# Attention stage: the experts' weights are split during image 2 instead of image 1, and the 16 scatters of an image are dealt out differently over its iterations

## The chip, the cores and the metric

The kernel runs on one core of a Trainium2 chip. The metric is the device time of one execution in microseconds (us). Engines are named as in the profile: PE (TensorE), PEld (its weight loads), DVE (VectorE), ACT (ScalarE), POOL (GpSimd), SP (SyncE).

## What is computed

The input is 16 images of 128 channels by 32 x 32 pixels. Three parts follow each other:

```
x = x + conv_attention(group_norm(x))     # multi-query attention, keys and values from strided depthwise convolutions
t = tokens(x)                             # (16, 1024, 128)
t = t + causal_attention(layer_norm(t))   # 1024 x 1024 scores per image, exp(W - max) * tril, normalised
t = t + experts(layer_norm(t))            # router, best 2 of 8 experts, silu(w1 x) * (w3 x), then w2
```

The change lies in the second part. Besides attention that part routes each token: for both choices of a token it finds the expert, the gate and a row number in a DRAM buffer `routed`, and it scatters the normalised token row to that row. The third part reads `routed` tile by tile.

## The kernel before, in words

There are three stages, one after the other: `conv_attention`, `attention_and_routing` (line 985 on) and `expert_tiles`. The changed stage runs from about 749 to 1393 us of the profiled execution.

In it every engine has a hand-written order: `period(b, slot)` for image b, and in each period eight iterations i = 0 to 7, one for each tile of 128 query rows. `over_image_pairs` (L970) calls the periods: b = 0 to 3 are written out, b = 4 to 13 are a loop over pairs, and b = 14 to 18 are written out again. Within a period the work of several images is interleaved:

- PE: for tile i of image b `scores` (L1624, four matmuls of 512 columns into one of two score banks), for tile i-2 `turn` (L1634, i-1 transposes of the masked exponentials), for tile i-3 `values` (L1649). In between stand preparations that share three PSUM work banks in turn ("v" values, "e" and "g" for the next image's scores, "x" transposes of image b+2, "r" and "l" router inputs and logits, "c" counts).
- DVE: `add` (tile i-3), `mask` (L1306, tile i-1), `tile_max` (L1300, tile i), and the routing arithmetic of images b-1 and b-2.
- ACT: the exponentials of tile i (L1497), the copies of turned tiles (L1509) and of the work banks (L1492), and the normalised rows: `token_norm` at i = 0 and 1, `route_norm` at i = 4 and 5.
- POOL: first the multiplication of the diagonal block of tile i-1 by a triangle (L1226); it waits for DVE's `mask`, and PE's `turn` of the same tile one iteration later waits for it (`diag_done`). After it come, in the same in-order queue, the late scatters of image b-3, two small powers (L1231 at i = 7, L1234 at i = 3), `split_low` in one period, and the early scatters of image b-2.

`scatters` (L1212) issues one indirect DMA (L1215) for a tile and choice; an image has 8 tiles x 2 choices = 16 of them, and the two tables at L964 and L965 say in which iteration each is issued. Early scatters run in period image+2, late ones in period image+3; the early group waits for the gates and the targets from DVE (L1247).

The experts' weights w1 and w3 are loaded by SP at the start of the stage (L1169, L1710). They are split into a rounded high part and a rest: in one period, `SPLIT_IMAGE`, ACT copies the high parts of expert i at the end of iteration i (`split_high`, L1513, two copies of 128 x 341; the one at i = 0 waits for all five loads), and POOL subtracts them in iteration i (`split_low`, L1205, two subtractions). Only the third stage uses the result.

Of the kernel before, what the change touches and what calls it, by code (L numbers as in the profile page):

```python
# [960 lines left out]
STATS_AT, MEANS_AT, SHIFT_AT = 6, 7, 0  # L961
ROUTE_MEANS_AT, ROUTE_SHIFT_AT = 3, 4
READY = 2
SCATTERS_AT = {5: (0, 1, 2), 6: (3, 4, 5), 7: (6,)}  # L964
LATE_SCATTERS_AT = {0: (7, 8), 1: (9, 10, 11), 2: (12, 13, 14), 3: (15,)}  # L965
SPLIT_IMAGE = 1
TABLE_IMAGES = 5


# [14 lines left out]
def attention_and_routing(nc, X, ident, table, routed, out, tokens, experts):  # L984
# [9 lines left out]
    with ExitStack() as ctx:  # L994
# [129 lines left out]
        def has(b):  # L1124

            return not isinstance(b, int) or 0 <= b < NB
# [33 lines left out]
        with nc.Block() as block:  # L1160
# [21 lines left out]
            def _(pool):  # L1182
# [16 lines left out]
                def fill_dummies():  # L1199
                    pool.wait_ge(casts, 1)  # L1200
                    for d in range(DUMMIES):
                        first = GROUPS * REGION + d * P
                        pool.dma_start(routed[first:first + P, :], pad[:, GROUPS + d, :]).then_inc(scattered[d % 2], 16)

                def split_low(e):  # L1205

                    for n, (w, high) in enumerate(experts.parts):
                        pool.wait_ge(w_high, 2 * e + n + 1)
                        whole = experts.of(w, e)
                        pool.tensor_tensor(whole, whole.bitcast(F32), experts.of(high, e).bitcast(F32), ALU.subtract)  # L1210

                def scatters(slot, which):  # L1212
                    for n in which:
                        t, k = n // TOP, n % TOP
                        pool.indirect_dma_start(  # L1215
                            out=routed,
                            out_offset=bass.IndirectOffsetOnAxis(ap=target_idx[:, slot, t, k:k + 1], axis=0),
                            in_=rows[:, slot, t, :], in_offset=None).then_inc(scattered[slot], 16)

                def period(b, slot):  # L1220
                    for i in range(TT):
                        image, _, j = tile(b, slot, i - 1)
                        if has(image):
                            pool.wait_ge(masked, image * TT + j + 1)
                            block_ = probs[:, j % 2, j * P:(j + 1) * P]
                            pool.tensor_tensor(block_, block_, tril[:], ALU.mult).then_inc(diag_done, 1)  # L1226
                        if i in LATE_SCATTERS_AT and has(b - 3):
                            scatters(1 - slot, LATE_SCATTERS_AT[i])
                        if i == MEANS_AT and has(b + 2):
# [11 lines left out]
                        if at(b, i) == (0, 6):  # L1241
                            fill_dummies()
                        if isinstance(b, int) and b == SPLIT_IMAGE:
                            split_low(i)
                        if i in SCATTERS_AT and has(b - 2):
                            if i == min(SCATTERS_AT):
                                pool.wait_ge(gates_ready, b - 1)  # L1247
# [3 lines left out]
                                pool.tensor_tensor(waited[:], nothing[:], nothing[:], ALU.add).then_inc(carried, 1)  # L1251
                            scatters(slot, SCATTERS_AT[i])

# [219 lines left out]
            def _(act):  # L1473
# [39 lines left out]
                def split_high(e):  # L1513

                    if e == 0:
                        act.wait_ge(experts.loaded, experts.LOADED)
                    for w, high in experts.parts:
                        act.activation(experts.of(high, e), experts.of(w, e).bitcast(F32), ACT.Copy).then_inc(w_high, 1)

                def token_norm(n, h):  # L1520
                    if h == 0:
                        act.wait_ge(ve_ready, 2 * (n - READY + 1))
                        act.activation(act_waited[:], ident[:, 0:1], ACT.Copy)
                    for t in range(TT // 2 * h, TT // 2 * (h + 1)):
                        last = act.activation(e_tok[:, t, :], XT[:, n, t, :], ACT.Identity,
                                              scale=ln_rs[:, t:t + 1], bias=ln_shift[:, t:t + 1])
                    last.then_inc(e_ready, 1)
# [17 lines left out]
                def period(b, slot):  # L1545
                    for i in range(TT):
# [18 lines left out]
                        if i == SHIFT_AT and has(b + 1) and not at(b + 1, i) == (READY - 1, i):  # L1565
                            token_norm(b + 1, 0)
                        if isinstance(b, int) and b == SPLIT_IMAGE:
                            split_high(i)
# [432 lines left out]
```

## Time and profile before

| | us |
|---|---|
| median of 3 runs | 1976.08 (1974.42 to 1978.5) |
| the profiled execution: its time | 1987.65 |
| the profiled execution: its span | 1985.8 |
| mean granted clock of PE, share of full | 0.974 |
| PE busy, share of the span | 92% |
| POOL busy, share of the span | 68% |

The durations used below come from the profiled execution, which is 11.6 us slower than the median of the timed runs. Windows are given in us from the start of the span. Matmul ends are modelled, so an idle time ahead of a matmul is somewhat too short.

### The profile page before, as it was taken

How to read it: one execution, taken by the hardware profiler on the slowest of the kernel's cores; microseconds unless marked ns; L12 is line 12 of the kernel's file. 1: busy time of each engine (PE TensorE's matmuls, PEld its weight loads, DVE VectorE, ACT ScalarE, POOL GpSimd, SP SyncE). 2: the span in 40 equal slices, each digit the busy share in tenths (PEclk: the TensorE clock that was granted, in tenths of full speed). 3: DMA queues.
4: the chain of work that ended last, by engine and by line, in shares of the span. 5: the costliest groups of instructions: out<-in, count | busy, mean ns of one | idle time of the engine just before them, and what ended most of it. 6: DMA issues, size and time to landing. Idle time of an engine off the chain costs nothing. (4 is left out here: it accounts for less than half of the span.)

```text
span 1985.8 us, 45704 instructions
## 1 busy us (share of the span) xinstructions
PE 1830.2 (92%) x11956; PEld 1387.7 (70%) x11956; DVE 1298.8 (65%) x3522; ACT 1074.3 (54%) x2480; POOL 1355.8 (68%) x1623
## 2 busy tenths in 40 slices
PE   3999999999999988999999999971899999999997
PEld 2666665666656645677676676651899999999997
DVE  3777777777777765788887888764444444444443
ACT  0555555555555554666656665631455555555553
POOL 1766767676677743466566566666688888888887
PEclk8999999999999999999999999995899999999999
DMA  6333333232332302111111111112344444444443
GB/s 212 88 77 78 74 79 79 68 81 67 80 81 69 80 18 96 54 42 53 38 44 54 37 43 52 41 56 67 54 64 65 65 63 66 62 64 65 64 66 48
DMA packets 175424, 131.92 MB, mean 66 GB/s; under 512 B 33437, under 2 KB 164933, under 8 KB 175301
## 3 DMA queue, kind: packets, MB, share of 16 engines
q0 software_dynamic: 55808, 52.50, 16.5%
q1 hardware_dynamic: 118341, 77.16, 14.7%
q8 instruction: 87, 1.43, 0.3%
q10 hardware_dynamic: 1152, 0.54, 0.1%
q14 instruction: 36, 0.29, 0.0%
HBM read 31.47 MB, written 46.71 MB: 39 GB/s over the span
## 5 line engine op out<-in xcount | busy, mean ns | idle before, releaser
L1821 POOL DMA_INDIRECT out<-f_y,f_rows x272 | 425.4, 1564 | 45.5 <-POOL f_waited L1819 41.7
L497 DVE TENSOR_REDUCE neg_max<-s_bank 128x2 f32<-128x512 f32 x512 | 328.4, 683 | 63.9 <-PE s_bank L792 61.4
L1884 DVE SCALAR_TENSOR_TENSOR f_hidden<-f_silu,f_rows,f_h_bank 128x341 f32<-128x341 f32 x272 | 155.3, 571 | 305.0 <-ACT f_silu L1853 272.9
L626 ACT ACTIVATE probsT<-st_bank 128x512 f32<-128x512 f32 x512 | 277.1, 596 | 71.3 <-PE st_bank L810 71.1
L1215 POOL DMA_INDIRECT routed<-a_rows,a_target_idx x256 | 253.0, 988 | 65.7 <-issue 65.5
L380 POOL TENSOR_TENSOR odd_sums<-probsT 128x512 f32<-128x512 f32 x128 | 162.2, 1275 | 126.4 <-ACT probsT L626 76.5
L1630 PE MATMUL a_score_bank<-t_eT,t_gT 128*128 128x512 f32 x512 | 240.8, 593 | 1.2 <-DVE a_val L1260 1.2
L1932 PE MATMUL f_y_bank<-w,f_hiddenT 114*128 (+1 forms) x1632 | 230.2, 277 | 1.3 <-ACT f_hiddenT L1845 1.3
L1845 ACT ACTIVATE f_hiddenT<-f_hT_bank 114x384 f32<-114x384 f32 x272 | 133.9, 492 | 142.1 <-PE f_hT_bank L1923 83.6
L1932 PEld LDWEIGHTS f_y_bank<-w,f_hiddenT 114*128 114x128 f32 (+1 forms) x1632 | 203.1, 191 | 8.3 <-issue 1.8
L1913 PE MATMUL f_h_bank<-w_high,f_xT_high 128*128 x544 | 195.9, 363 | 0.0
L810 PE MATMUL st_bank<-q_stack,k_stack 98*128 98x512 f32 x512 | 194.2, 460 | 1.2 <-ACT probsT L626 1.2
L792 PE MATMUL s_bank<-k_stack,q_stack 96*128 96x256 f32 x1024 | 182.2, 296 | 13.5 <-DVE neg_max L497 7.4
L792 PEld LDWEIGHTS s_bank<-k_stack,q_stack 96*128 96x128 f32 x1024 | 159.4, 193 | 46.4 <-DVE neg_max L497 21.5
L1853 ACT ACTIVATE f_silu<-f_h_bank 128x341 f32<-128x341 f32 x272 | 124.3, 457 | 123.3 <-PE f_h_bank L1916 121.3
L1303 DVE TENSOR_REDUCE a_row_neg_max<-a_score_bank 128x1 f32<-128x1024 f32 x128 | 156.6, 1223 | 44.9 <-PE a_score_bank L1630 24.4
L1913 PE MATMUL f_h_bank<-w,f_xT_high 128*128 x544 | 173.0, 320 | 0.0
L1655 PEld LDWEIGHTS a_sum_bank<-a_val,a_causal_probsT 128*128 128x128 f32 x1152 | 141.8, 192 | 25.9 <-issue 15.6
L1655 PE MATMUL a_sum_bank<-a_val,a_causal_probsT 128*128 128x129 f32 x1152 | 153.5, 278 | 4.6 <-ACT a_causal_probsT L1509 3.5
L810 PEld LDWEIGHTS st_bank<-q_stack,k_stack 98*128 98x128 f32 x512 | 84.2, 191 | 100.1 <-ACT probsT L626 55.9
L366 POOL DMA_DIRECT2D q_stack<-q_low x256 | 138.0, 544 | 4.0 <-issue 4.0
L1497 ACT ACTIVATE a_causal_probs<-a_score_bank,a_row_neg_max 128x128 f32<-128x128 f32 (+7 forms) x128 | 94.7, 740 | 80.4 <-DVE a_row_neg_max L1303 55.2
(228 smaller groups left out, 3721.1 us busy)
## 6 DMA issues: line engine op xcount, KB each, us to landing
q_stack<-q_high SPq DMA_DIRECT2D x512, 64.0 KB, 2.1
f_rows<-routed SPq DMA_DIRECT2D x272, 66.0 KB
q_stack<-q_low POOLq DMA_DIRECT2D x256, 64.0 KB, 2.3
out<-X SPq DMA_DIRECT2D x16, 512.0 KB
X<-in_x SPq DMA_DIRECT2D x1, 6144.0 KB, 21.7
out<-f_y,f_rows POOLq DMA_INDIRECT x272
q_stack<-max_rows SPq DMA_DIRECT2D x256, 4.0 KB
routed<-a_rows,a_target_idx POOLq DMA_INDIRECT x256
```

The lines of the kernel that those rows point to most:

```text
L380: pool.tensor_tensor(key_sum(i // 2, CHUNKS_PER_PAIR * (i % 2) + c), probsT[:, i % 4, c, 0, :], probsT[:, i % 4, c, 1, :], ALU.add).then_i ...
L497: dve.tensor_reduce(neg_max[:, i % 2, CT * j:CT * (j + 1)], s_bank[h % 2][:], AX_X, ALU.max, negate=True).then_inc(max_ready, 1)
L626: act.activation(probsT[:, i % 4, c, lt, :], st_bank[lt][:], ACT.Exp).then_inc(exp_done, 1)
L792: last = pe.matmul(s_bank[h % 2][:, t, :], q_stack[0:STACK, h, t * P:(t + 1) * P], k_stack[0:STACK, slot, :], start=(t == 0), stop=(t == C ...
L810: pe.matmul(st_bank[lt][:], k_stack[:, slot, lt * P:(lt + 1) * P], q_stack[:, h:h + 2, :].rearrange("p h c -> p (h c)"), start=True, stop= ...
L1215: pool.indirect_dma_start(out=routed, out_offset=bass.IndirectOffsetOnAxis(ap=target_idx[:, slot, t, k:k + 1], axis=0), in_=rows[:, slot, ...
L1303: dve.tensor_reduce(neg_max[:, i % 2:i % 2 + 1], s_bank[i % 2][:], AX_X, ALU.max, negate=True).then_inc(max_ready, 1)
L1630: last = pe.matmul(s_bank[i % 2][:, 512 * h:512 * (h + 1)], gT[:, slot, i * P:(i + 1) * P], eT[:, slot, 512 * h:512 * (h + 1)], start=True ...
L1655: last = pe.matmul(o_bank[:], probsT[:, i % 2, t, :], val[:, slot, t, :], start=(t == 0), stop=(t == i))
L1821: pool.indirect_dma_start(out=out, out_offset=bass.IndirectOffsetOnAxis(ap=rows[:, i, TOKEN:TOKEN + 1].bitcast(I32), axis=0), in_=y[:, i, ...
L1913: pe.matmul(bank[:, 0:PADDED], xT_high[:, n % (2 * AHEAD), :], parts[part][:, of_expert], start=(part == 0), stop=False, skip_group_check= ...
L1932: last = pe.matmul(y_bank[:], hiddenT[0:m, n % 2, j, :], w2[0:m, bass.ds(e, 1), j, :], start=(j == 0), stop=(j == CHUNKS - 1))
```

## The change

Three constants change and nothing else. The pairs of subtractions and copies of the weights move from period 1 to period 2. Of the 16 scatters, 7 were early (3, 3, 1 in iterations 5, 6, 7) and 9 late (2, 3, 3, 1 in iterations 0 to 3); now 6 are early (2, 3, 1) and 10 late (3, 4, 2, 1).

```diff
-SCATTERS_AT = {5: (0, 1, 2), 6: (3, 4, 5), 7: (6,)}
-LATE_SCATTERS_AT = {0: (7, 8), 1: (9, 10, 11), 2: (12, 13, 14), 3: (15,)}
-SPLIT_IMAGE = 1
+SCATTERS_AT = {5: (0, 1), 6: (2, 3, 4), 7: (5,)}
+LATE_SCATTERS_AT = {0: (6, 7, 8), 1: (9, 10, 11, 12), 2: (13, 14), 3: (15,)}
+SPLIT_IMAGE = 2
```

## Rows read from the trace of the kernel before

**Rows 1.** The page: span, and busy time of each engine
```profile
span 1985.8 us, 45704 instructions
PE 1830.2 (92%) x11956; PEld 1387.7 (70%) x11956; DVE 1298.8 (65%) x3522; ACT 1074.3 (54%) x2480; POOL 1355.8 (68%) x1623
```
**Rows 2.** Windows of periods 1, 2, 3 and 6: length, busy by engine, PE clock, DMA
```profile
779.30:823.80 44.50, 36.49 (x202) 26.25 (x202) 25.34 (x78) 28.01 (x65) 21.09 (x28) 0.92 0.18 52
823.80:858.40 34.60, 34.17 (x208) 24.79 (x207) 29.47 (x102) 22.57 (x51) 14.11 (x19) 1.00 0.10 28
858.40:894.40 36.00, 34.80 (x212) 25.24 (x211) 29.62 (x103) 22.47 (x51) 23.11 (x28) 1.00 0.14 46
...
967.00:1003.40 36.40, 34.88 (x211) 25.16 (x211) 29.63 (x103) 22.69 (x51) 23.04 (x28) 1.00 0.14 45
```
**Rows 3.** Timeline of ACT in period 1: start, duration, instruction, idle before and releaser
```profile
788.72 0.87 ACT L1518 ACTIVATE w_high<-w 128x341 fp32r<-128x341 f32 x2 [6.15 <-DMA w<-in_w2T]
```
**Rows 4.** Timeline of PE in period 1
```profile
790.12 2.08 PE L1620 MATMUL a_work_bank<-t_wvT,t_eT 128*128 128x128 f32 x8 [6.25 <-ACT a_causal_probsT L1509]
791.99 2.49 PE L1655 MATMUL a_sum_bank<-a_val,a_causal_probsT 128*128 128x129 f32 x16
...
801.41 0.33 PE L1645 MATMUL a_work_bank<-ident,a_causal_probs 128*128 128x128 f32 x1 [0.69 <-POOL a_causal_probs L1226]
```
**Rows 5.** Instructions on the tile w_high: ns min/median/max, first and last start
```profile
L1518 ACT ACTIVATE w_high<-w x16: 474/489/502, 788.7 to 820.9; 128x341 fp32r<-128x341 f32 x16
L1210 POOL TENSOR_TENSOR w<-w,w_high x16: 896/912/925, 789.3 to 822.7; 128x341 fp32r<-128x341 f32 x16
```
**Rows 6.** Timeline of POOL in period 2, tile 5's diagonal
```profile
850.16 0.47 POOL L1226 TENSOR_TENSOR a_causal_probs<-a_causal_probs,a_tril 128x128 f32<-128x128 f32 x1
```
**Rows 7.** Timeline of PE in period 2, `turn` of tiles 4 and 5
```profile
846.24 0.33 PE L1645 MATMUL a_work_bank<-ident,a_causal_probs 128*128 128x128 f32 x1 [0.43 <-ACT X L1492]
...
850.11 0.90 PE L1645 MATMUL a_work_bank<-ident,a_causal_probs 128*128 128x128 f32 x6
```
**Rows 8.** Timeline of POOL in period 6 (loop), diagonals of tiles 0, 1, 2, 5
```profile
970.93 0.45 POOL L1226 TENSOR_TENSOR a_causal_probs<-a_causal_probs,a_tril 128x128 f32<-128x128 f32 x1 [1.35 <-DVE a_causal_probs L1310]
...
977.07 0.45 POOL L1226 TENSOR_TENSOR a_causal_probs<-a_causal_probs,a_tril 128x128 f32<-128x128 f32 x1 [1.93 <-DVE a_causal_probs L1310]
977.68 1.00 POOL L1215 DMA_INDIRECT routed<-a_rows,a_target_idx  x1 [0.15 <-issue]
...
981.25 0.46 POOL L1226 TENSOR_TENSOR a_causal_probs<-a_causal_probs,a_tril 128x128 f32<-128x128 f32 x1
...
995.09 0.47 POOL L1226 TENSOR_TENSOR a_causal_probs<-a_causal_probs,a_tril 128x128 f32<-128x128 f32 x1
```
**Rows 9.** Timeline of PE in period 6, `turn` of tiles 2 and 5
```profile
980.34 0.38 PE L1645 MATMUL a_work_bank<-ident,a_causal_probs 128*128 128x128 f32 x2
981.76 0.33 PE L1645 MATMUL a_work_bank<-ident,a_causal_probs 128*128 128x128 f32 x1 [1.04 <-issue]
...
995.61 0.33 PE L1645 MATMUL a_work_bank<-ident,a_causal_probs 128*128 128x128 f32 x1 [0.37 <-issue]
```
**Rows 10.** Timeline of DVE in period 6, mask of tile 2 and maximum of tile 4
```profile
978.99 0.55 DVE L1310 SCALAR_TENSOR_TENSOR a_causal_probs<-a_score_bank,a_causal_probs 128x384 f32<-128x384 f32 x1
...
983.85 1.23 DVE L1303 TENSOR_REDUCE a_row_neg_max<-a_score_bank 128x1 f32<-128x1024 f32 x1 [0.41 <-PE a_score_bank L1630]
```
**Rows 11.** Timeline of ACT in period 6, copy of the first "x" bank
```profile
990.01 0.59 ACT L1492 ACTIVATE X<-a_work_bank 128x512 f32 x1
```
**Rows 12.** All scatters by source line: ns min/median/max, first and last start
```profile
L1215 POOL DMA_INDIRECT routed<-a_rows,a_target_idx x256: 957/973/2057, 846.5 to 1386.0; - x128
```
**Rows 13.** Timeline of POOL after the last image's attention (period 16)
```profile
1338.96 0.96 POOL L1215 DMA_INDIRECT routed<-a_rows,a_target_idx  x1 [0.30 <-issue]
1339.95 1.67 POOL L1234 TENSOR_TENSOR a_rt_rs<-a_rt_ve,t_minus_half 128x8 f32<-128x8 f32 x1
```
**Rows 14.** Timeline of DVE in period 16, the shift that needs that power
```profile
1341.65 0.17 DVE L1338 SCALAR_TENSOR_TENSOR a_rt_shift<-a_rt_mv,a_rt_rs 128x8 f32<-128x8 f32 x1 [5.13 <-POOL a_rt_rs L1234]
```

## The prediction

> **What bounds the kernel now.** I read the page first: PE is busy 92% of the span and POOL 68% [rows 1]. That average hides stages with different limits, so I cut the attention stage into its periods, from one row maximum of tile 0 to the next. In the loop a period takes 36.4 us with PE busy 34.88, DVE 29.63, ACT 22.69 and POOL 23.04 [rows 2]: PE sets the pace, and it stands still for some 1.5 us of each period. Two periods differ. Period 1, in which the weights are split, takes 44.5 us. Period 2, which has neither the split nor any late scatter, takes 34.6 us, with PE busy 34.17 of it [rows 2]. So I looked for what holds PE in each of the two.
>
> In period 1, ACT stands before its first copy of weights for 6.15 us, until the last load of w2 has landed [rows 3]; `split_high` of expert 0 waits for all five loads. Behind it in ACT's queue stand the copies of turned tiles, and PE waits 6.25 us for one [rows 4]. The granted clock of the window is 0.92 against 1.00 in the others [rows 2], and just after the gap eight matmuls take 2.08 us: after standing still PE restarts at the lower of its two levels (1.2 GHz). The gap costs more than its own length.
>
> In a loop period PE has two listed waits, both in `turn`, both at the last transpose, which needs the diagonal block from POOL: 1.04 us for tile 2 and 0.37 us for tile 5 [rows 9]. The trace calls both "issue". But POOL finishes tile 2's diagonal at 981.25 + 0.46 = 981.71, PE goes on at 981.76, and DVE had finished its mask at 978.99 + 0.55 = 979.54 [rows 8 to 10]. POOL was late because the three scatters of iteration 2 stand ahead of the diagonal. It is the same for tile 5 behind the three scatters of iteration 5.
>
> **The change part by part.**
> *Scatters at iteration 2: three to two.* A scatter is 0.97 us, and with the 0.30 us between two of them a slot is 1.3 us [rows 12, 13]. With two, the diagonal of tile 2 starts at 981.25 - 1.3 = 979.95, after DVE's mask (979.54), and ends at 980.4. Transposes follow each other at 0.11 us (six take 0.90 in [rows 7], one alone 0.33: 0.57 / 5), so PE wants it at 980.34 + 0.22 = 980.56. The wait goes whole, and in starts it is 981.76 - 980.56 = 1.2 us.
>
> *What is late next.* Not all of that stays. The second part of `turn` of tile 4 needs a work bank that ACT frees by its first copy of "x", done at 990.01 + 0.59 = 990.6 [rows 11]. That copy follows the exponentials of tile 4, and these DVE's maximum of tile 4, which now waits only 0.41 us for PE [rows 10]. DVE and with it ACT can move up by some 0.5 us, no more. Period 2 shows the same place as a wait of 0.43 us on ACT [rows 7]. I keep 0.5 of the 1.2.
>
> *Scatters at iteration 5: three to two.* The diagonal of tile 5 moves from 995.09 to about 993.8. PE's wait, 0.37 as listed and some 0.5 in starts, goes. Gain 0.5; nothing between here and the end of the period is short of it.
>
> *Scatters at iterations 0 and 1: two to three and three to four.* They stand ahead of the diagonals of tiles 0 and 1. POOL idles 1.35 us before the one and 1.93 us before the other, waiting for DVE [rows 8]. One more slot of 1.3 us fits into each. I cost it at nothing; the cover left is 0.05 and 0.6 us. PE does not stand waiting for tile 0's diagonal anywhere in the period. If the cover at tile 1 went, each further us would reach PE. Iterations 6, 7 and 3 keep their counts.
>
> [...]
>
> Together a loop period gains 0.5 + 0.5 = 1.0 us. Bounds: 0.4 (only the second wait, as listed) and 36.4 - 34.6 = 1.8 (a period without late scatters [rows 2]). I take 1.0 because the ACT wait of rows 7 is still there at 34.6. Late scatters stand in periods 3 to 15, 13 of them: -13 us, bounds -5 and -23.
>
> *Period 1 without the split.* Nothing waits for the loads: they landed at 788.7 [rows 3] and ACT asks for them now after 824. The period becomes like period 2, less some routing: 34.6 to 35. Gain at least the 6.25 of PE's wait, at most 44.5 - 34.6 = 9.9. I take 9.6, near the upper end, since the masks' waits (0.69 for one [rows 4]) and the lower clock go too.
>
> *Period 2 with the split.* ACT gets 16 copies of 0.49 us, 7.8 us, onto 22.57; POOL 16 subtractions of 0.91 us, 14.6 us, onto 14.11 [rows 2, 5]. Neither fills the 34.6 us. But each pair of subtractions, 1.8 us, stands ahead of a diagonal and itself waits for ACT's copies. Tiles 1 and 2: about 0.5 and 0.7, as 0.69 in period 1. The copy at iteration 4 delays ACT where PE waits for it already [rows 7]: 0.9. Tile 5's diagonal comes just in time today (850.16 for a `turn` that starts at 850.11 [rows 6, 7]); the pair adds 1.8, ACT's lateness about 1.8, one scatter fewer takes off 1.3: 2.3. Tile 6, behind three scatters and a pair: 0.7. Tile 7, behind the power, a pair and a scatter: 1.1. Sum 6.2 us. Bounds: 1.5 (all but the two nearest waits covered) and 12 (two thirds of the added POOL and ACT time exposed).
>
> *The end of the stage.* After the last diagonal POOL issues image 13's late scatters without a gap, then the power at 1339.95; DVE waits 5.13 us for that power and all of the remaining routing and scatters hang on it [rows 13, 14]. Ten late scatters in place of nine: +1.3 us. The later counts only swap between periods.
>
> *Third stage:* same rows, same weights: 0.
>
> **The sum.** -9.6 + 6.2 - 13 + 1.3 = -15.1 us. Against the profiled execution's own 1987.65 that is 1972.5; against the median of the runs, 1976.08, it is 1961. The profiled execution stands 11.6 us above that median, so I carry the difference over, not the total.
>
> **Rivals.**
> *A. The wait moves.* PE's waits in the loop are closed, but DVE and ACT follow so closely that each period gets back what it loses, at tile 4's bank or at tile 1's mask. For: the 0.43 us on ACT in [rows 7]; DVE at 29.63 of 36.4. Against: period 2 did run in 34.6. Then only -9.6 + 6.2 + 1.3 = -2.1 is left: 1974. Chance 0.10.
>
> *B. Iteration 1 gets too full (slower).* Four scatters and tile 0's diagonal stand ahead of tile 1's diagonal. If a slot there took over 1.3 + 0.6 / 4 = 1.45 us, PE would wait; at 1.9 us it would wait 1.8 us and lose 0.8 per period beyond the gain. 13 x 0.8 - 2.1 = +8: 1984. It decides against the change from a slot of about 1.75 us on. Against it: medians of 0.97 us. [...] Chance 0.05.
>
> *C. The split hits image 2 harder,* since mask, subtractions, power and scatters share one queue there: 12 in place of 6.2, so 1967. Chance 0.10.
>
> *D. The stall of period 1 isn't removed* because something else (the values' bank, the tokens' norm) waits there for as long. Then the split in image 2 comes on top: +6.2 - 1.5 (the few waits of the split) - 13 + 1.3, about 1969. Nothing in ACT's row points to another releaser. Chance 0.03.
>
> **How the numbers follow.** The forecast has 0.72; A 0.10, B 0.05, C 0.10, D 0.03. About 0.2% (4 us) is what a measurement of this kernel can tell from no change. The forecast, C and D lie below 1972; A lies within; B above. I move a little of the forecast's weight to the middle for the bounds of the loop term: faster 0.84, same 0.10, slower 0.06. The range takes in the loop term from -5 to -21 and image 2's from 3 to 12 us: 1952 to 1971.
>
> **What would show it.** Right: the window of period 1 near 35 us at clock 1.00, with no wait of ACT for a load; period 2 near 41 us, with PE waits on POOL's diagonals at tiles 2, 5 and 7; loop periods near 35.4, without the 1.04 and the 0.37 in `turn`, and a wait on ACT's "x" copy that has grown; POOL's idle before tile 1's diagonal down to about 0.6; ten late scatters before the power in period 16. Wrong: loop periods still at 36 or more, a new PE wait at `turn` of tile 1, or a period 2 above 45.

## The result, and the profile after

The changed kernel takes 1969.21 us (median of 8 runs, 1967.47 to 1971.43), the kernel before in the same comparison 1977.29 (8 runs, 1972.32 to 1982.37). The ratio is 0.9959, 95% interval 0.9949 to 0.9970: 8.1 us less. Forecast was 1961, some 15 to 16 us less. The sign was right; the time lies inside the range, but the gain is half of what was forecast.

The first thing to see is that the two profiled executions differ by more than the timed runs do. The page of the changed kernel:

```profile
span 1969.2 us, 45704 instructions
PE 1829.0 (93%) x11956; PEld 1388.1 (70%) x11956; DVE 1297.8 (66%) x3522; ACT 1071.4 (54%) x2480; POOL 1352.7 (69%) x1623
```

Its span is 16.6 us below the 1985.8 of [rows 1], twice the timed difference. The windows of the same four periods (columns as in [rows 2]):

```profile
780.10:814.90 34.80, 34.01 (x202) 24.71 (x201) 24.82 (x77) 22.08 (x49) 7.35 (x12) 1.00 0.23 67
814.90:854.00 39.10, 35.76 (x209) 25.02 (x208) 30.88 (x103) 28.38 (x67) 24.45 (x30) 1.00 0.08 23
854.00:891.10 37.10, 34.97 (x211) 25.21 (x211) 29.95 (x103) 22.80 (x51) 25.28 (x31) 1.00 0.14 44
961.00:996.00 35.00, 34.58 (x211) 25.25 (x211) 29.48 (x103) 22.54 (x51) 22.96 (x28) 1.00 0.15 47
```

Against [rows 2], period 1 fell from 44.5 to 34.8 us with the clock back at 1.00, period 2 rose from 34.6 to 39.1, period 3 from 36.0 to 37.1, and a loop period fell from 36.4 to 35.0. Stage time (defined below) fell by 19.8 us, from 641.4 to 621.6, and the rest of the span took 3.2 more. Between these two profiles the total of the priced steps comes out better than priced. So the open question was not where the gain of this profile went, but why the timed runs show half of it.

The cost of the split in image 2 shows in PE's timeline of the changed kernel, all of its listed waits in periods 2 and 3:

```profile
829.53 0.33 PE L1645 MATMUL a_work_bank<-ident,a_causal_probs 128*128 128x128 f32 x1 [0.68 <-POOL a_causal_probs L1226]
839.17 0.33 PE L1645 MATMUL a_work_bank<-ident,a_causal_probs 128*128 128x128 f32 x1 [0.42 <-ACT X L1492]
845.88 0.33 PE L1645 MATMUL a_work_bank<-ident,a_causal_probs 128*128 128x128 f32 x1 [1.88 <-POOL a_causal_probs L1226]
856.93 0.33 PE L1645 MATMUL a_work_bank<-ident,a_causal_probs 128*128 128x128 f32 x1 [0.74 <-POOL a_causal_probs L1226]
866.56 0.33 PE L1645 MATMUL a_work_bank<-ident,a_causal_probs 128*128 128x128 f32 x1 [0.97 <-POOL a_causal_probs L1226]
878.91 0.33 PE L1645 MATMUL a_work_bank<-ident,a_causal_probs 128*128 128x128 f32 x1 [0.42 <-ACT X L1492]
```

In order of time these are the diagonals of tile 2, then ACT's "x" copy at tile 4, then the diagonals of tiles 5 and 7, and in period 3 that of tile 1, and tile 4's "x" copy again. The prediction named these places, but for the wait at tile 1 in period 3. There the four scatters of iteration 1 start late, because POOL still works off the backlog of period 2.

### The profile page after: what moved, and what is told of

Read it like the earlier page. It is cut to its first block and busy times, and to the rows that moved or that the text cites. A ratio compares the mean times of both kernels' runs of the same rounds, so it can differ in the third digit from the quotient of the medians.

```text
span 1969.2 us, 45704 instructions
## 1 busy us (share of the span) xinstructions
PE 1829.0 (93%) x11956; PEld 1388.1 (70%) x11956; DVE 1297.8 (66%) x3522; ACT 1071.4 (54%) x2480; POOL 1352.7 (69%) x1623
## 3 DMA queue, kind: packets, MB, share of 16 engines
q0 software_dynamic: 55808, 52.50, 16.6%
```

## The experiments

The first four kernels ran on one chip with common runs of the kernel before, and so did the next four and the last four. Stage times below run from the first row maximum of image 0 to POOL's first instruction of the third stage, so that neither neighbour stage enters.

**e1: the kernel before, profiled again.** No edit.

> The kernel before, unchanged, profiled beside the others. The two profiles so far differ by 16.6 us of span, the timed medians by only 8.1 us. Theory 1 (the first profile of before was an unusually slow execution, the part that was slow is not the loop): loop periods 36.3 us again, but the first or third stage some 8 us shorter. Theory 2 (the loop of before has more than one rhythm from execution to execution): loop periods below 36 us, near 35.6, and the span near 1976. Theory 3 (the profile is as before): span 1984 to 1987, loop periods 36.3, and the timed runs are faster for a reason that no profile shows. Ratio 1.000 within 0.002.

Measured: ratio 0.9997 (0.9984 to 1.0011); span 1974.6, against 1985.8 in the first profile. A loop period is 35.24 us. Windows of periods 2, 3 and 6:

```profile
825.90:860.50 34.60, 34.18 (x207) 24.81 (x207) 29.48 (x102) 22.54 (x51) 14.12 (x19) 1.00 0.09 28
860.50:895.60 35.10, 34.68 (x212) 25.22 (x211) 29.54 (x102) 22.54 (x51) 23.08 (x28) 1.00 0.15 47
966.10:1001.40 35.30, 34.77 (x212) 25.21 (x212) 29.56 (x103) 22.56 (x51) 23.01 (x28) 1.00 0.15 46
```

Theory 2 holds: the same program has more than one rhythm. What differs is at iteration 2. In e1, DVE's add of tile 7 comes right behind the matmuls it waits for; then POOL's diagonals of tiles 1 and 2 and PE's `turn` of tiles 2, 4 and 5 follow, all in the loop period that starts at 966.1:

```profile
973.74 0.16 DVE L1318 TENSOR_SCALAR a_row_eps<-a_sum_bank 128x1 f32<-128x1 f32 x1 [0.19 <-PE a_sum_bank L1655]
```
```profile
975.01 0.45 POOL L1226 TENSOR_TENSOR a_causal_probs<-a_causal_probs,a_tril 128x128 f32<-128x128 f32 x1 [0.85 <-DVE a_causal_probs L1310]
...
979.19 0.46 POOL L1226 TENSOR_TENSOR a_causal_probs<-a_causal_probs,a_tril 128x128 f32<-128x128 f32 x1
```
```profile
979.27 0.76 PE L1645 MATMUL a_work_bank<-ident,a_causal_probs 128*128 128x128 f32 x3
...
988.92 0.33 PE L1645 MATMUL a_work_bank<-ident,a_causal_probs 128*128 128x128 f32 x1 [0.42 <-ACT X L1492]
...
992.80 1.09 PE L1645 MATMUL a_work_bank<-ident,a_causal_probs 128*128 128x128 f32 x6
```

In the first profile the same add waited 1.40 us in period 6, and 1.05 to 1.41 us in every period from 3 on but one, the one that began at 1076.1. Three rows of the first profile show it (adds of tile 7 in the periods that began at 967.0 and 1076.1, and PE's wait at tile 2 in the latter):

```profile
975.79 0.16 DVE L1318 TENSOR_SCALAR a_row_eps<-a_sum_bank 128x1 f32<-128x1 f32 x1 [1.40 <-PE a_sum_bank L1655]
...
1083.71 0.16 DVE L1318 TENSOR_SCALAR a_row_eps<-a_sum_bank 128x1 f32<-128x1 f32 x1 [0.26 <-PE a_sum_bank L1655]
```
```profile
1089.86 0.33 PE L1645 MATMUL a_work_bank<-ident,a_causal_probs 128*128 128x128 f32 x1 [0.23 <-POOL a_causal_probs L1226]
```

Where the add came in time, PE waited 0.23 us at tile 2, not 1.04. That period still took 36.07 us, because two other steps of it are late by comparison with e1, by 0.9 and 2.1 us (DVE's add of tile 0 and ACT's copy of the counts):

```profile
1091.74 0.16 DVE L1318 TENSOR_SCALAR a_row_eps<-a_sum_bank 128x1 f32<-128x1 f32 x1 [0.61 <-remote]
```
```profile
1090.99 0.29 ACT L1492 ACTIVATE a_counts<-a_work_bank 128x144 f32<-128x144 f32 x1 [2.69 <-remote]
```

So the length of that period alone would not have shown what the lateness costs; the waits do. The chain is: add of tile 7, mask of tile 1, diagonal of tile 1, three scatters, diagonal of tile 2. Each late step passes its 1.1 us on. The idle time of 1.93 us ahead of tile 1's diagonal in [rows 8] was this lateness too; it is 0.85 in e1. And PE's wait of 0.42 us for ACT's "x" copy at tile 4 is there already.

**e2, e3, e4: the two parts alone, and both.**

```diff
# e2
-SPLIT_IMAGE = 1
+SPLIT_IMAGE = 2
# e3
-SCATTERS_AT = {5: (0, 1, 2), 6: (3, 4, 5), 7: (6,)}
-LATE_SCATTERS_AT = {0: (7, 8), 1: (9, 10, 11), 2: (12, 13, 14), 3: (15,)}
+SCATTERS_AT = {5: (0, 1), 6: (2, 3, 4), 7: (5,)}
+LATE_SCATTERS_AT = {0: (6, 7, 8), 1: (9, 10, 11, 12), 2: (13, 14), 3: (15,)}
# e4: e2 and e3 together, the changed kernel
```

> SPLIT_IMAGE = 2 alone, scatters as before. From the profile of after: period 1 shrinks from 44.5 to 34.8 (-9.7), period 2 grows from 34.7 to about 39 and period 3 by about 1. With three scatters instead of two at iteration 5 of period 2 tile 5's diagonal is another 1.3 us late, so period 2 near 40. Sum -9.7 + 5.5 + 1 = -3 us: 1974, ratio 0.9985. Rival (the split costs nothing in image 2): -9.7, 1967.5, ratio 0.995. Rival (it costs all it saves): 1977, ratio 1.000.

> The new deal of the scatters alone, SPLIT_IMAGE = 1. If the loop period falls from 36.3 to 35.0 in every execution, 13 x 1.3 = -17, plus 1.3 at the end of the stage: near 1961, ratio 0.992. If the loop of before is often faster than its first profile shows (theory 2 of the first run), the gain is what remains of 8.1 after the split's 4: near 1972, ratio 0.9975. In its profile: periods 35.0, no wait of PE in turn of tiles 2 and 5, PE wait in period 1 still 6.3 us.

> The changed kernel once more, on the same chip as the three above. Ratio 0.996 as measured; loop periods 34.97, periods 1, 2 and 3 at 34.9, 39.0 and 37.1. If the effects of the two parts add, its difference from before is the sum of those of e2 and e3 within 1 us.

| | ratio to before (95%) | stage, us | loop period, us |
|---|---|---|---|
| e1 before | 0.9997 (0.9984 to 1.0011) | 629.8 | 35.24 |
| e2 split only | 0.9982 (0.9970 to 0.9995) | 625.0 | 35.24 |
| e3 scatters only | 0.9973 (0.9961 to 0.9984) | 625.1 | 34.98 |
| e4 both | 0.9964 (0.9951 to 0.9977) | 621.8 | 34.98 |

(The loop period is the distance of two row maxima of tile 0; the windows are rounded to 0.1.) The parts give 4.8 and 4.7 us of stage time; both give 8.0, 1.5 less than the sum. The first three periods show where the 1.5 comes from. Periods 1 to 3 of e3, then of e2, then periods 2 and 3 of e4 and its last row maximum of tile 0 to the end of the stage:

```profile
780.80:825.50 44.70, 36.73 (x202) 26.49 (x201) 25.25 (x77) 27.98 (x65) 21.00 (x28) 0.92 0.18 52
825.50:860.10 34.60, 34.17 (x209) 24.90 (x208) 29.52 (x103) 22.54 (x51) 13.15 (x18) 1.00 0.09 26
860.10:895.00 34.90, 34.47 (x212) 25.20 (x211) 29.57 (x102) 22.54 (x51) 22.99 (x28) 1.00 0.15 47
```
```profile
779.20:814.10 34.90, 34.10 (x202) 24.81 (x201) 24.85 (x78) 22.10 (x49) 7.38 (x12) 1.00 0.23 67
814.10:854.40 40.30, 35.67 (x208) 24.92 (x207) 30.86 (x103) 28.40 (x67) 25.45 (x31) 1.00 0.08 24
854.40:890.40 36.00, 34.83 (x211) 25.14 (x211) 29.86 (x102) 22.71 (x51) 25.45 (x31) 1.00 0.15 46
```
```profile
816.10:855.10 39.00, 35.62 (x207) 24.88 (x207) 30.82 (x102) 28.41 (x67) 24.42 (x30) 1.00 0.08 23
855.10:892.20 37.10, 34.96 (x212) 25.20 (x211) 29.95 (x102) 22.88 (x51) 25.34 (x31) 1.00 0.14 44
1276.70:1374.90 98.20, 41.16 (x265) 32.05 (x263) 53.47 (x178) 23.30 (x54) 65.39 (x71) 0.71 0.20 62
```

By the distances of the row maxima, the split in image 2 costs 5.7 us in period 2 and 1.0 in period 3 with the old deal (e2 against e1), and 4.5 and 2.1 with the new one (e4 against e3): 6.6 in all either way. PE's wait for tile 5's diagonal in period 2 is 3.15 us in e2 and 1.88 in e4, one scatter apart; the fourth scatter of iteration 1 takes 0.97 of this back at tile 1 of period 3, a wait that e2 doesn't have.

```profile
846.27 0.33 PE L1645 MATMUL a_work_bank<-ident,a_causal_probs 128*128 128x128 f32 x1 [3.15 <-POOL a_causal_probs L1226]
```

Moving the split saves what period 1 loses to the loads, and that varies from execution to execution: period 1 of the kernel before took 44.5, 46.2 and 43.1 us in its three profiles. In e1 the loads are not the reason: PE waits only 0.25 us longer than in the first profile (6.50 against 6.25), but then it stays at the lower clock for longer (granted clock of the window 0.89 against 0.92). The 16 matmuls behind the gap take 3.65 us, where [rows 4] has 2.49:

```profile
792.58 3.65 PE L1655 MATMUL a_sum_bank<-a_val,a_causal_probsT 128*128 128x129 f32 x16
```

e3, which leaves the split in image 1, has 44.8 us there. No scatter is issued in period 1, so its 4.7 us hold 1.5 us that its edit did not make, and this is the 1.5 us by which the sum is too large; without it the parts add. The deal of the scatters gives 0.26 us per loop period, not 1.0: of e3's two alternatives the second is met.

**e5 and e6: which of the moves counts.**

```diff
# e5
-SCATTERS_AT = {5: (0, 1, 2), 6: (3, 4, 5), 7: (6,)}
+SCATTERS_AT = {5: (0, 1), 6: (2, 3, 4), 7: (5, 6)}
# e6
-LATE_SCATTERS_AT = {0: (7, 8), 1: (9, 10, 11), 2: (12, 13, 14), 3: (15,)}
+LATE_SCATTERS_AT = {0: (7, 8, 9), 1: (10, 11, 12), 2: (13, 14), 3: (15,)}
```

> Only the scatters of iteration 5 go from three to two (early 2, 3, 2), late ones and the split as before. In the profile of the kernel before taken beside e2 to e4 PE loses some 0.2 to 0.3 us per period at turn of tile 5, and tile 2's wait is hidden by the wait for ACT's x copy at tile 4. Theory (the gain of the new deal in a normal execution is tile 5's wait alone): loop periods 34.97 to 35.0 as with the whole deal, total 13 x 0.26 = -3.4 us, no extra scatter at the stage's end: 1973, ratio 0.9983. Rival (it is tile 2's wait): loop periods 35.24, ratio 1.000.

> Only the scatters of iteration 2 go from three to two (late 3, 3, 2, 1), early ones and the split as before. Theory as for the run above: loop periods 35.24, no gain, ratio 1.000. Rival (tile 2's wait, the larger one in the prediction, is what counts): loop periods near 35.0 or below, ratio 0.998. In the prediction's terms it should have given 0.5 us per period, 6.5 us.

e5: ratio 0.9984 (0.9974 to 0.9993), loop period 34.98, as with the whole deal. e6: ratio 0.9994 (0.9985 to 1.0003), loop period 35.14, so 0.1 where none was expected. Moving one scatter away from iteration 5 gives all that the new deal gives per period in such an execution. This rests on the loop periods; the timed ratios of e5, e6 and e3 overlap and can't rank them. e5 shows the price of the tenth late scatter too. From the last row maximum of tile 0 to the end of the stage it takes 97.0 us, e3 98.3:

```profile
1277.10:1374.10 97.00, 41.13 (x265) 32.05 (x263) 53.46 (x178) 23.30 (x54) 64.47 (x71) 0.71 0.20 62
```
```profile
1279.50:1377.80 98.30, 41.16 (x265) 32.05 (x263) 53.45 (x178) 23.30 (x54) 65.40 (x71) 0.71 0.20 62
```

**e7 and e8: the lateness put back.** e7 is the kernel before, e8 is e3, both with five statistics of a constant tile more (the tile `late_st` takes the results, and nobody reads them). Excerpt:

```diff
                     dve.wait_ge(o_full, n)
+                    if i == TT - 1:
+                        for k in range(5):
+                            dve.bn_stats(late_st[:, k, :], ident[:])
                     dve.tensor_scalar(row_eps[:], o_bank[:, P:], ATTN_EPS, None, ALU.add).then_inc(eps_added, 1)
```

> The kernel before with five extra statistics of DVE (about 1.05 us) ahead of the add of tile 7, once per period. They imitate what the first profile of before showed and the later one doesn't: the add of tile 7 starting 1.1 us late. Output unchanged. Theory (the 1.04 us wait at tile 2 and the 36.3 us period come from that lateness passing through mask of tile 1 and the three scatters of iteration 2): loop periods 36.1 to 36.4, wait of PE at turn of tile 2 about 1 us, total +12 to +14 us: 1989, ratio 1.0065. Rival (something else made that execution slow): the delay is covered, loop periods below 35.5, ratio under 1.002.

> The new deal of the scatters (split in image 1) with the same 1.05 us of extra DVE work ahead of the add of tile 7. If two scatters at iteration 2 leave room for the lateness, the loop period stays at 35.0 to 35.3, total near 1973, some 15 us under the run above: then the new deal is worth 1.0 to 1.3 us per period wherever the lateness occurs, as the prediction had it. If four scatters at iteration 1 and the DVE chain pass the delay on anyway, the period is 36 and the difference between the two under 4 us.

e7: ratio 1.0080 (1.0067 to 1.0093), 1992.2 us. e8: ratio 1.0013 (1.0002 to 1.0024), 1978.8 us. PE's waits in one loop period of e7 at tiles 2 and 5, and in one of e8 at tile 4:

```profile
1019.50 0.33 PE L1649 MATMUL a_work_bank<-ident,a_causal_probs 128*128 128x128 f32 x1 [1.01 <-POOL a_causal_probs L1227]
1033.32 0.33 PE L1649 MATMUL a_work_bank<-ident,a_causal_probs 128*128 128x128 f32 x1 [0.36 <-POOL a_causal_probs L1227]
```
```profile
1022.64 0.33 PE L1649 MATMUL a_work_bank<-ident,a_causal_probs 128*128 128x128 f32 x1 [0.42 <-ACT X L1496]
```

e7 brings back the waits of [rows 9] within 0.03 us (1.01 and 0.36 for 1.04 and 0.37). e8 has neither. With the add late, the new deal is worth 13.4 us in the medians; with the add in time, 5 us (e3). Most loop periods alternate in both: 35.6 and 37.6 us in e7, 34.9 and 36.7 in e8. The longer ones have an extra of their own (last section), and the difference between the kernels is 0.8 to 0.9 us in either kind; it is 1.2 us in periods 4 and 13, where no alternation shows. The expected 1973 for e8 was missed by 6 us; its four longer periods make about 7. A DVE step made late is thus enough to make the first profile's waits. (There ACT's copy of the turned tile 1 was late as well, which these two kernels don't imitate.) What made it late in that one execution is another question, and these two runs don't answer it.

**e9 to e11: a better place for the split.** `SPLIT_FROM = 11` lets expert 0 be split in iteration 3 of period 1 and expert 7 in iteration 2 of period 2: after the loads have landed, and before image 0's early scatters.

```diff
-SPLIT_IMAGE = 2
+SPLIT_FROM = 11
...
-                        if isinstance(b, int) and b == SPLIT_IMAGE:
-                            split_low(i)
+                        if isinstance(b, int) and 0 <= TT * b + i - SPLIT_FROM < EXPERTS:
+                            split_low(TT * b + i - SPLIT_FROM)
...
-                        if isinstance(b, int) and b == SPLIT_IMAGE:
-                            split_high(i)
+                        if isinstance(b, int) and 0 <= TT * b + i - SPLIT_FROM < EXPERTS:
+                            split_high(TT * b + i - SPLIT_FROM)
# e10 besides: early 2, 3, 2 and late 2, 4, 2, 1; e11 besides: early 2, 3, 2 and late 2, 3, 3, 1
```

> The changed kernel, with the split spread from iteration 3 of period 1 to iteration 2 of period 2: after the loads have landed (788.7, where iteration 3 of period 1 begins near 793) and before the early scatters of image 0 (iteration 5 of period 2). Theory (the split is dear in image 2 because each pair of subtractions shares POOL's queue with scatters and the power): it costs 1.7 us in period 1 and 1 in period 2, and period 3 is back at 35.0: 2.7 instead of the 4.2 + 2.1 us that periods 2 and 3 show after the change. 3.6 us less than the changed kernel: 1965.7, ratio 0.9945. Rival (it costs the same wherever it stands): no difference from the changed kernel, ratio 0.9964.

> As the run above, with one scatter moved back to the early group: early 2, 3, 2, late 2, 4, 2, 1. Nine late scatters instead of ten stand ahead of the power after the last image: 1.3 us less, loop periods 34.97. 1964.4, ratio 0.994. If the extra scatter at iteration 7 delays tile 7's diagonal or token_norm, the loop grows by over 0.1 us per period and the gain is gone.

> As the run above, with the late scatters as before the change (2, 3, 3, 1), so that only iteration 5 is lightened. In a normal execution the wait at tile 2 is hidden by ACT's x copy, so loop periods 34.98 and the same time as the run above within 1 us, ratio 0.994. If iteration 2's third scatter counts, 1 to 2 us more.

| | ratio to before (95%) | median, us | stage, us |
|---|---|---|---|
| e9 | 0.9943 (0.9929 to 0.9958) | 1965.18 | 617.0 |
| e10 | 0.9941 (0.9928 to 0.9954) | 1963.49 | 616.1 |
| e11 | 0.9934 (0.9918 to 0.9950) | 1963.61 | 615.5 |

Periods 1, 2 and 3 of e9:

```profile
780.20:816.10 35.90, 34.31 (x202) 24.78 (x201) 24.95 (x78) 25.70 (x59) 15.82 (x22) 1.00 0.22 65
816.10:851.60 35.50, 34.66 (x207) 24.86 (x206) 29.72 (x102) 24.66 (x57) 18.21 (x24) 1.00 0.09 26
851.60:886.60 35.00, 34.58 (x212) 25.31 (x211) 29.55 (x102) 22.52 (x51) 23.04 (x28) 1.00 0.15 47
```

Together 106.4 us, where e4 takes 34.9 + 39.0 + 37.1 = 111.0. The same 32 instructions of the split cost 4.6 us less, 2.0 in place of 6.6, where no scatter stands beside them in POOL's queue; both small powers stand beside them in either place. All three are faster than the kernel before, clear of noise. Against the changed kernel, which ran on other chips, it is the stage times that show the gain (617.0 to 615.5 against 621.8); the intervals of all three ratios overlap that of the changed kernel (0.9949 to 0.9970). Among themselves the three can't be told apart. e11 has the late scatters of the kernel before: of the new deal it keeps only the two at iteration 5.

**e12: the kernel before, profiled a third time.** No edit.

> One more profile of the kernel before, to see which rhythm it has. The first profile of it had the add of tile 7 late and loop periods of 36.3, the second had not and 35.24. If lateness is the exception, as the timed runs suggest (46 of 48 between 1972 and 1981), loop periods 35.24 and a span of 1970 to 1978.

Loop periods 35.23 us, add of tile 7 in time, one time of 1975.81. The first profile remains the only one of the kernel before in which the add is late. It is also slower, at 1987.65 us, than any of the 83 timed executions of the kernel before in all comparisons (at most 1983.93).

## Why the prediction was wrong in its largest term

*Period 1* was priced at -9.6 us, and between the two first profiles it is -9.6. Between e1 and e4 it is -11.4, since PE stayed at the lower clock for longer in e1. Right, as was the reason: no load wait, clock at 1.00.

*Period 2* was priced at +6.2 us. It is +4.4 there and +1.2 to +2.0 in period 3, 5.6 to 6.4 in all. Of its single terms, tile 2 (0.7) measured 0.68, tile 5 (2.3) measured 1.88 and tile 7 (1.1) measured 0.74. For tiles 1 and 6 (0.5 and 0.7) no wait is listed, and tile 4's (0.9) stayed at the 0.42 it had before. Tile 1 of period 3 (0.97) was missing; I had costed the fourth scatter of iteration 1 at nothing, which holds in nearly all of the loop but not behind the backlog of the split. So the places are right in the main, and that the sum came so near is partly luck.

*The end of the stage* was priced at +1.3 us; e3 against e5 shows 1.3. From e1 to e3 the same stretch grows only from 98.2 to 98.4 us, because period 15 lies in it and loses tile 5's wait there (0.92 us in e1).

*The loop term failed*, -13 us. In an execution like the first profile it was even too small: 36.3 to 34.97, over 1.3 us per period, and e7 against e8 confirms its size at 13.4 us in total. In the other two profiles of the kernel before the loop period is 35.24. From e1 to e3 periods 3 to 14 together lose 3.2 us, and period 15 about 1.1 more: some -4.4, outside even the stated bounds of -5 and -23, which were read from the first profile too. The step that failed is the one that took the 1.04 us at tile 2 for a property of the schedule and kept 0.5 us of it in every period. It hung on an add of DVE that came 1.1 us late. Without that, the diagonal of tile 2 is late by some 0.3 us only, and nearly all of this is hidden at ACT's "x" copy, as the prediction said of half of the wait: moved alone (e6), tile 2's scatter gives 0.1 us per period. What stays is tile 5's part, priced at 0.5 and measured at 0.26 (e5).

The prediction also noted that the profiled execution was 11.6 us slower than the median and carried the difference over all the same. The 11 periods from 4 to 14 took 11.4 us more in it than in e1: the gap was the lateness. A saving made out of what only this execution lost could not be carried over to the others.

Where the add comes in time in both kernels (e1 and e4) the stage falls by 8.0 us: -11.4 in period 1, +6.4 in periods 2 and 3, -3.1 in periods 4 to 14 and +0.1 behind them. That the measured time lies inside the stated range says little, for the range is not what its sentence says: with both terms at their ends together the sum runs from about 1950 to 1975, with one at a time from 1953 to 1969.

*The rivals.* A had the right place (tile 4's bank takes back what tile 2 gives) but tile 5's part stayed, so its 1974 was too little gain. B didn't come. POOL's slots are as short as before (median of all scatters 970 ns, against 973), and in the loop the four scatters of iteration 1 cost PE nothing but for one period. From the period that starts at 961.0:

```profile
969.57 0.96 POOL L1215 DMA_INDIRECT routed<-a_rows,a_target_idx  x1 [0.30 <-issue]
970.56 0.46 POOL L1226 TENSOR_TENSOR a_causal_probs<-a_causal_probs,a_tril 128x128 f32<-128x128 f32 x1
```

The diagonal of tile 1 starts behind the fourth scatter without any idle time, so the cover is used up on POOL's side: the 0.6 us of the prediction was a rest of the 1.93 us, and in time there are only 0.85, less than a slot. It ends at 971.02, and PE's `turn` of tile 1 starts at 971.36:

```profile
971.36 0.38 PE L1645 MATMUL a_work_bank<-ident,a_causal_probs 128*128 128x128 f32 x2
```

Some 0.3 us are left, so one more slot there would be too many. In the period that starts at 1065.9 PE does wait for it:

```profile
1076.74 0.33 PE L1645 MATMUL a_work_bank<-ident,a_causal_probs 128*128 128x128 f32 x1 [0.20 <-POOL a_causal_probs L1226]
```

C and D didn't come either.

## What to carry to other kernels

Before a wait is costed, look at it in every period of the trace and compare a period in which its input came in time: a wait that one execution shows may be that execution's. If the profiled execution is slower than the timed median by more than the runs scatter, find the lines that hold the difference before anything is priced from them. In an in-order queue, work that only fills time (here the split) goes after its loads and away from the other fillers: here that made it cost 2.0 us in place of 6.6. Before a difference between two profiles is credited to an edit, compare the stretches that the edit doesn't touch: period 1, which the deal of the scatters doesn't touch, differed by 1.5 us between e1 and e3.

## What the runs showed of the hardware that was not expected

The same program on the same inputs ran its loop in 36.3 us per period in one profile and in 35.24 in two others. The trace shows DVE, and ACT's next copy too, starting 1.1 us later behind PE's `values` of tile 7, with PE's own rows at the same spacing. PE's values of tile 7 and its one transpose behind them, and ACT's copy of that transpose, in the first profile and then in e1 (DVE's adds are shown above, 975.79 and 973.74):

```profile
972.66 1.95 PE L1655 MATMUL a_sum_bank<-a_val,a_causal_probsT 128*128 128x129 f32 x16
974.45 0.27 PE L1645 MATMUL a_work_bank<-ident,a_causal_probs 128*128 128x128 f32 x1
```
```profile
975.83 0.28 ACT L1509 ACTIVATE a_causal_probsT<-a_work_bank 128x128 f32<-128x128 f32 x1 [1.69 <-PE a_work_bank L1645]
```
```profile
971.75 1.95 PE L1655 MATMUL a_sum_bank<-a_val,a_causal_probsT 128*128 128x129 f32 x16
973.53 0.27 PE L1645 MATMUL a_work_bank<-ident,a_causal_probs 128*128 128x128 f32 x1
```
```profile
973.84 0.28 ACT L1509 ACTIVATE a_causal_probsT<-a_work_bank 128x128 f32<-128x128 f32 x1 [0.64 <-PE a_work_bank L1645]
```

From PE's transpose to ACT's copy it is 1.38 us in the one and 0.31 in the other. Since the ends of matmuls are modelled, PE's rows can't tell whether its results came late or were taken late. Why is open; no run here provoked it other than by added work.

In e7 and e8, with five instructions more per period on DVE, periods 5, 7, 9 and 11 have one stretch each in which DVE stands still for 2.8 to 3.1 us with no releaser. In e8:

```profile
1034.66 0.16 DVE L1322 TENSOR_SCALAR a_row_eps<-a_sum_bank 128x1 f32<-128x1 f32 x1 [2.96 <-issue]
```

The loop holds two periods and turns five times (periods 4 to 13). The stretch stands in the last iteration of the second period of a turn, in each turn but the last, and makes that period some 1.9 us longer than its neighbour. The kernels without the added instructions don't show it. Its cause wasn't tested.
